# A graph network on one core: differences of running counts taken where they are read, the averaging pass in two column halves, narrow comparisons by fours

**Profile.** The page is one execution under the profiler, slowest core; times in us unless marked ns, Lnnn a source line. Parts: engine busy times, 40 slices in busy tenths (PEclk is TensorE's granted clock), DMA queues, the critical chain, the costliest instruction groups (busy, mean ns, idle before and its releaser), DMA issues. The chain is left out here.

```text
span 6207.8 us, 94099 instructions
## 1 busy us (share of the span) xinstructions
PE 4204.6 (68%) x22251; PEld 2687.4 (43%) x22252; DVE 3789.9 (61%) x8621; ACT 1432.4 (23%) x3697; POOL 1944.8 (31%) x1798
## 2 busy tenths in 40 slices
PE   2686787775866666675767547478892677726774
PEld 1244333322335555333555423345552555525663
DVE  8988877775447776635777654502206566664555
ACT  3620000111113332011333111101001444414442
POOL 1510011232017772004777000000000767507772
PEclk7965799987975666786666679789996677665555
DMA  0002101112235553043555148464551555514443
GB/s 4 0 0 106 71 32 42 63 74 77 85 134 174 169 169 78 7 174 100 173 169 167 22 155 254 123 236 164 189 212 41 165 155 152 138 40 128 132 127 73
DMA packets 370970, 709.96 MB, mean 114 GB/s; under 512 B 56684, under 2 KB 280973, under 8 KB 348301
## 3 DMA queue, kind: packets, MB, share of 16 engines
q1 hardware_dynamic: 297613, 516.21, 24.1%
q0 software_dynamic: 73216, 192.01, 11.9%
HBM read 539.62 MB, written 168.40 MB: 114 GB/s over the span
## 5 line engine op out<-in xcount | busy, mean ns | idle before, releaser
L1034 POOL DMA_INDIRECT g_e_got<-relation_table,g_e_idx x832 | 806.3, 969 | 1109.9 <-ACT g_e_idx L957 894.8
L1034 POOL DMA_INDIRECT ga_e_got<-gat_table,ga_e_idx x416 | 430.8, 1036 | 1554.6 <-ACT ga_e_idx L957 1432.1
L1667 PE MATMUL psum<-adj_hot_s,adj_hot_d 128*128 128x512 f16 (+1 forms) x2912 | 639.7, 383 | 182.6 <-issue 82.3
L1134 PE MATMUL psum<-g_e_wtd,g_e_hot 128*128 128x136 f32 x1664 | 427.7, 418 | 163.1 <-DVE g_e_wtd L1311 137.6
L1667 PEld LDWEIGHTS psum<-adj_hot_s,adj_hot_d 128*128 128x128 f16 x2912 | 280.8, 104 | 542.0 <-issue 228.2
L1034 POOL DMA_INDIRECT gb_e_got<-gat_table,gb_e_idx x416 | 400.2, 962 | 304.5 <-ACT gb_e_idx L957 191.7
L1134 PEld LDWEIGHTS psum<-g_e_wtd,g_e_hot 128*128 128x128 f32 x1664 | 346.5, 285 | 216.5 <-DVE g_acc L1324 177.1
L1649 DVE TENSOR_SCALAR adj_hot_s<-adj_wide,adj_node 128x3200 f16<-128x3200 f16 x416 | 434.8, 1045 | 0.0
L1892 PE MATMUL psum<-ggn_adj_buf,ggn_M 128*128 128x512 f32 (+1 forms) x1050 | 403.7, 547 | 2.8 <-PEq L652 2.8
L1087 PE MATMUL psum<-g_q,g_e_hot_q 128*128 x2496 | 333.6, 286 | 75.1 <-issue 44.5
L1134 PE MATMUL psum<-ga_e_wtd,ga_e_hot 128*128 128x260 f32 x832 | 327.5, 562 | 69.3 <-DVE ga_e_wtd L1311 68.0
(11 more groups left out here) (532 smaller groups left out, 8163.1 us busy)
## 6 DMA issues: line engine op xcount, KB each, us to landing
ggn_adj_buf<-adjacency_t SPq DMA_DIRECT2D x75, 1600.0 KB, 6.7
relation_table<-g_tab_out SPq DMA_DIRECT2D x50, 1024.0 KB, 3.8
adjacency<-adj_row SPq DMA_DIRECT2D x25, 1600.0 KB, 5.2
nb_a<-adjacency SPq DMA_DIRECT2D x25, 1600.0 KB, 7.4
adjacency_t<-nb_flip SPq DMA_DIRECT2D x25, 1600.0 KB, 11.6
g_e_hot_q<-by_dst_gather SPq DMA_DIRECT2D x208, 128.0 KB, 3.0
g_e_hot<-by_dst_scatter SPq DMA_DIRECT2D x52, 512.0 KB
g_e_hot_p<-by_dst_gather SPq DMA_DIRECT2D x208, 128.0 KB, 2.4
```

The lines of the kernel that those rows point to most:

```text
L1034: pool.indirect_dma_start(got[:, q, u, :], None, table[:, :], bass.IndirectOffsetOnAxis(ap=idx[:, q, u:u + 1], axis=0)).then_inc(s_got[q], 16)
L1134: pe.matmul(k.psum[:, SUM_BANK + u, 0:FW], hot[:, b, q * GRP + u, :], wtd[:, q, u, :], start=True, stop=True).then_inc(s_sum[u], 1)
L1667: last = pe.matmul(k.psum[:, b, 0:n], hot_d[:, q, :], hot_s[:, q, a:a + n], start=False, stop=False, skip_group_check=True)
```

**Starting point.**

| what | value |
| --- | --- |
| median of 3 runs (lowest, highest) | 6211.01 us (6204.02, 6223.03) |
| the profiled execution, and its span | 6209.65 us, 6207.8 us |
| busy share of the span: PE, DVE, ACT, POOL | 68%, 61%, 23%, 31% |
| build: GpSimd's subtraction (L1635), 128x3200 | 24 times, 6930 ns each, the last from 1497.5 us |
| build: store of a row block, issue to landing | 5.2 us |
| build: longest narrow comparison (L1648), while GpSimd subtracts | 5.59 us |
| build: start of a narrow comparison to start of the next operation | 0.17 us |
| averaging pass: reduction of a row block (L1787), 128x3200 | 25 times, 3488 ns each |
| averaging pass: VectorE's copies out of PSUM (L1785) | 51.9 and 3.5 us in all |
| averaging pass: DMA landing, load and store of a row block | 7.4 us, 11.6 us (medians) |
| sorting: comparison of two operands, 128x2048 (L577) | 2282 ns each |

**Reference program.**

```python
# layer 1: mean over neighbours
neigh_sum = segment_sum(user_states[edge_dst], edge_src, num_segments=n)
counts = segment_sum(ones(edge_src.shape[0]), edge_src, num_segments=n)
neigh_mean = neigh_sum / maximum(counts, 1.0)[:, None]
neigh_msg = where(counts[:, None] > 0, neigh_mean @ W_neigh.T + b_neigh, 0)
out = relu(user_states @ W_self.T + b_self + neigh_msg)
...
# layer 2: three rounds of a sum over neighbours and a gated update
m = h @ weight[i]
agg = segment_sum(m[src], dst, num_segments=n_nodes)
h = gru_cell(agg, h, w_ih, w_hh, b_ih, b_hh)
```

**Modification.**

- Placing: VectorE makes the four narrow one-hot matrices of a group in one comparison of two operands (values now in 16 bits) instead of four comparisons with a scalar; ScalarE and GpSimd wait for it.
- Build: GpSimd no longer subtracts. The running counts themselves are stored, straight from ScalarE's copies, of which there are still three buffers.
- Averaging pass: it reads running counts in 50 half row blocks, all 25 of the columns 0 to 2047 first, then all 25 of the other 1152. VectorE takes the difference of two neighbouring ones. Transposes go through the four PSUM banks that the matmuls of that half don't use, and ScalarE alone empties them.

```diff
@@ -309,10 +309,11 @@
                     for h in range(SETS):
 
                         dve.wait_ge(s_used[h], i + 1)
+                        dve.tensor_tensor(oh_p[:, h, :, :], over_mid(k.iota16[0:EP, 0:P], PER),
+                                          over_last(pcol16[:, ds(i * (SETS * PER) + h * PER, PER)], P),
+                                          ALU.is_equal).then_inc(s_oh[h], 1)
                         for u in range(PER):
                             t = ds(i * (SETS * PER) + (h * PER + u), 1)
-                            dve.tensor_scalar(oh_p[:, h, u, :], k.iota16[0:EP, 0:P], pcol[:, t], None,
-                                              ALU.is_equal).then_inc(s_oh[h], 1)
                             dve.tensor_scalar(oh_t[:, h, u, :], k.iota16[0:EP, :], tcol[:, t], None,
                                               ALU.is_equal).then_inc(s_oh[h], 1)
                 c = Chain(dve, s_d2)
@@ -332,7 +333,7 @@
                 with pe.Fori(0, ET // (SETS * PER)) as i:
                     for h in range(SETS):
                         for u in range(PER):
-                            pe.wait_ge(s_oh[h], i * (2 * PER) + (2 * u + 2))
+                            pe.wait_ge(s_oh[h], i * (PER + 1) + (u + 2))
...
                         for u in range(PER):
-                            act.wait_ge(s_oh[h], i * (2 * PER) + (2 * u + 1))
+                            act.wait_ge(s_oh[h], i * (PER + 1) + 1)
...
                     for h in range(SETS):
                         pool.wait_ge(s_used[h], i + 1)
-                        pool.wait_ge(s_oh[h], i * (2 * PER) + (2 * PER - 1))
+                        pool.wait_ge(s_oh[h], i * (PER + 1) + 1)
                         pool.nop(nofuse=True)
                         pool.tensor_tensor(put[:, h, 1, :, :], oh_p[:, h, :, :],
                                            over_last(W[:, ds(i * (SETS * PER) + h * PER, PER)], P),
...
@@ adjacency @@
         zero = sb("zero", [P, 512], F16)
...
+        s_st = [sem(f"s_st{h}") for h in range(3)]
         with nc.Block() as block:
...
-                for j in range(NT):
-                    for h in range(2):
-                        pool.wait_ge(s_cum[h], j + 2)
-                    if j >= 2:
-                        pool.wait_ge(s_st[j % 2], 16 * (j // 2))
-                    if j == 0:
-                        pool.tensor_copy(row[:, 0, :], cum[:, 0, :]).then_inc(s_row, 1)
-                    else:
-                        pool.tensor_tensor(row[:, j % 2, :], cum[:, j % 3, :], cum[:, (j - 1) % 3, :],
-                                           ALU.subtract).then_inc(s_row, 1)
...
-                    if j >= 2:
-                        act.wait_ge(s_row, j - 1)
+                    if j >= 3:
+                        act.wait_ge(s_st[j % 3], 16 * (j // 3))
                     act.activation(cum[:, j % 3, 0:half], acc[:, 0:half], ACT.Copy).then_inc(s_cum[0], 1)
                     act.activation(cum[:, j % 3, half:NP], acc[:, half:NP], ACT.Copy).then_inc(s_cum[1], 1)
 
             @block.sync
             def _(sp):
                 for j in range(NT):
-                    sp.wait_ge(s_row, j + 1)
-                    sp.dma_start(rows[j], row[:, j % 2, :]).then_inc(s_st[j % 2], 16)
-                sp.wait_ge(s_st[0], 16 * ((NT + 1) // 2))
-                sp.wait_ge(s_st[1], 16 * (NT // 2))
-
+                    for h in range(2):
+                        sp.wait_ge(s_cum[h], j + 2)
+                    sp.dma_start(rows[j], cum[:, j % 3, :]).then_inc(s_st[j % 3], 16)
+                for h in range(3):
+                    sp.wait_ge(s_st[h], 16 * ((NT + 2 - h) // 3))
...
@@ neighbours @@
     RING = 3
...
+    sides = (columns_of(NP)[:4], columns_of(NP)[4:])
+    groups = [(side, j, b, at, n) for side in range(2) for j in range(NT) for b, at, n in sides[side]]
+    before = {(side, j): i for i, (side, j, b, _, _) in reversed(list(enumerate(groups))) if b == sides[side][0][0]}
+    WB = 4 * 512
+
-        a = sb("a", [P, RING, NP], F32)
-        flip = sb("flip", [P, 2, NT, P], F32)
+        cum = sb("cum", [P, 1 + RING, WB], F32)
+        a = sb("a", [P, 2, WB], F32)
+        flip = sb("flip", [P, 2, WB // P, P], F32)
+
+        steps_of = [(side, j) for side in range(2) for j in range(NT)]
+
+        def ends(i):
+            side, j = steps_of[i]
+            return before[side, j] + len(sides[side])
+
+        def bank_of(g):
+            side, _, b, _, _ = groups[g]
+            return b + 4 if side == 0 else b - 4
+
+        def width(i):
+            return sum(n for _, _, n in sides[steps_of[i][0]])
+
...
+                def store(i):
+                    side, j = steps_of[i]
+                    at, n = sides[side][0][1], width(i)
+                    sp.wait_ge(s_act, ends(i))
                     with nc.allow_non_contiguous_dma("blocks of the transpose"):
+                        sp.dma_start(rows_t[:, at // P:(at + n) // P, j * P:(j + 1) * P],
+                                     flip[:, i % 2, 0:n // P, :]).then_inc(s_st[i % 2], 16)
+
+                for i, (side, j) in enumerate(steps_of):
+                    at, n, q = sides[side][0][1], width(i), i % (RING + 1)
+                    if i >= RING + 1:
+                        sp.wait_ge(s_a, i - RING + 1)
+                    sp.dma_start(cum[:, q, 0:n], rows[j][:, at:at + n]).then_inc(s_in[q], 16)
+                    if i >= RING:
+                        store(i - RING)
+                for i in range(2 * NT - RING, 2 * NT):
+                    store(i)
+                sp.wait_ge(s_st[0], 16 * NT)
+                sp.wait_ge(s_st[1], 16 * NT)
...
             @block.vector
             def _(dve):
                 c = Chain(dve, s_d)
-                for j in range(NT):
-                    for b, at, n in parts:
-                        if (j * C + b) % 2 == 1:
-                            empty(dve, j, b, at, n, lambda d, x: dve.tensor_copy(d, x)).then_inc(s_dve, 1)
-                    taken(dve, (j + 1) * C)
-                    c.link(dve.tensor_reduce(part[:, :], flip[:, j % 2, :, :], AX.X, ALU.add))
-                    c.link(dve.tensor_tensor(degree[:, :], degree[:, :], part[:, :], ALU.add))
+                c.link(dve.memset(degree[:, :], 0.0))
+
+                def degrees(i):
+                    side, j = steps_of[i]
+                    at, n = sides[side][0][1] // P, width(i) // P
+                    dve.wait_ge(s_act, ends(i))
+                    c.link(dve.tensor_reduce(part[:, at:at + n], flip[:, i % 2, 0:n, :], AX.X, ALU.add))
+                    c.link(dve.tensor_tensor(degree[:, at:at + n], degree[:, at:at + n], part[:, at:at + n], ALU.add))
+
+                for i, (side, j) in enumerate(steps_of):
+                    q, n = i % (RING + 1), width(i)
+                    dve.wait_ge(s_in[q], 16 * (i // (RING + 1) + 1))
+                    if i >= 2:
+                        dve.wait_ge(s_tr, ends(i - 2))
+                    if j == 0:
+                        dve.tensor_copy(a[:, i % 2, 0:n], cum[:, q, 0:n]).then_inc(s_a, 1)
+                    else:
+                        dve.tensor_tensor(a[:, i % 2, 0:n], cum[:, q, 0:n], cum[:, (i - 1) % (RING + 1), 0:n],
+                                          ALU.subtract).then_inc(s_a, 1)
+                    if i >= 2:
+                        degrees(i - 2)
+                degrees(2 * NT - 2)
+                degrees(2 * NT - 1)
...
             @block.tensor
             def _(pe):
-                for j in range(NT):
-                    q = j % RING
-                    pe.wait_ge(s_in[q], 16 * (j // RING + 1))
-                    for b, at, n in parts:
-                        pe.matmul(k.psum[:, b, 0:n], X[:, j, :], a[:, q, at:at + n], start=j == 0, stop=j == NT - 1)
-                        taken(pe, j * C + b)
-                        for u in range(n // P):
-                            last = pe.transpose(k.psum[:, 7, u * P:(u + 1) * P], a[:, q, at + u * P:at + (u + 1) * P],
-                                                k.ident[:, :])
-                        last.then_inc(s_tr, 1)
-
-            def empty(eng, j, b, at, n, copy):
-                if j >= 2:
-                    eng.wait_ge(s_st[j % 2], 16 * (j // 2))
-                    eng.wait_ge(s_d, 2 * (j - 1))
-                eng.wait_ge(s_tr, j * C + b + 1)
-                return copy(flip[:, j % 2, at // P:(at + n) // P, :], k.psum[:, 7, 0:n].rearrange("p (a b) -> p a b", b=P))
+                for g, (side, j, b, at, n) in enumerate(groups):
+                    i = side * NT + j
+                    if g == before[side, j]:
+                        pe.wait_ge(s_a, i + 1)
+                    if side == 1 and j == 0:
+                        pe.wait_ge(s_act, before[1, 0])
+                    at -= sides[side][0][1]
+                    pe.matmul(k.psum[:, b, 0:n], X[:, j, :], a[:, i % 2, at:at + n], start=j == 0, stop=j == NT - 1)
+                    if j >= 1:
```

(123 more changed lines are left out.)

**Estimate beforehand.** TensorE was taken to pace the build, TensorE and DMA to floor the averaging pass, and VectorE to be full in the placing. 6211 - 60 - 50 - 5 gave about 6096 us, range 6050 to 6145.

**Effect.** The edit saved 1.6% of the run time.

The kernel after takes 6115.6 us (median; 6107.36 to 6121.84) against 6212.24 us measured beside it: a ratio of 0.9844, 95% interval 0.9832 to 0.9856, 96.6 us less. The forecast was 6096 us, 115 us less.

The account below looks back on a forecast made before the run.

Parts of the forecast that it names:

- The build: Count matrix build: without GpSimd's subtraction TensorE's 48.9 us wait for VectorE's one-hot rows goes, copy waits stay; 60 us off.
- the end of the stage: Build: the last GpSimd subtraction, 6.9 us, also leaves the end; part of the 60 us.
- a steadier clock: Build: a little of the 60 us was to come from a steadier clock; no separate size given.
- The step that failed: Averaging pass: one PSUM bank makes TensorE wait for each copy; four in turn nearly remove that wait; pass 50 us less.
- The floor by transfers: Averaging pass: DMA share 0.80 of 325 us sets a floor of 260 us.
- The forecast of 272 us: Averaging pass: expected length after the change, about 272 us, 50 less than the 325 us taken as before.
- VectorE's forecast of 185 us busy: Averaging pass: VectorE gains 90 us of subtractions, loses 55 us of copies; near 185 us, below the floor.
- TensorE's floor of 245 us: Averaging pass: TensorE, busy 245.5 of 325 us before, sets a floor of about 245 us.
- The placing: Placing: one 512-element comparison, some 0.55 us, replaces four short ones at 0.17 us; 0.1 us per group, 5 to 10 us.
- GpSimd's multiplication goes on holding VectorE up: Placing: GpSimd's multiplication, 1344 ns, holds up one narrow comparison per group of four; this was to stay.
- The way to the slower side: Averaging pass: every step waits for an 8 us half store; 50 steps take 400 us, total near 6235 us; slower given 0.04.

**Why the prediction was right, and where its steps were not.**

The kernel went from 6212.24 to 6115.6 us. The forecast was 6096 us with a range of 6050 to 6145, and the time lies in it. The measured outcome has three main causes. Two gain: GpSimd's subtraction no longer holds up VectorE's comparisons (the build, 68.0 us less), and VectorE no longer empties PSUM between its own reductions (59.8 of the 75.9 us that the averaging pass lost). One loses: an unchanged loop of VectorE now loads its code anew in every turn (57.3 us more).

**The build, right in mechanism, near in size.** The forecast said that GpSimd's subtraction stops VectorE's comparisons, that TensorE then runs out of one-hot rows, and that its removal gives 60 us, some of it from the end of the stage and a little from a steadier clock. The stage fell from 704.4 to 636.4 us, 68.0; 7.0 of them lie behind the last copy out of PSUM (12.9 to 5.9 us), as forecast. The clock gave nothing: it was granted at 0.90 in both. With the subtraction put back into the kernel after, into a tile that nobody reads, the stage took 705.7 us and the kernel 6187.87: the subtraction itself is the cost, by being carried out beside VectorE, not the chain of copy, subtraction and store. TensorE's wait for VectorE's rows, 48.9 us before and absent after, was 60.2 us in that kernel. A held comparison of the kernel before took up to 6.27 us, somewhat longer than the 5.59 us that the table of before calls the longest. The Trainium skill's page Advanced Engine Details and Errata, section VectorE Performance Modes, says that GpSimd and those VectorE instructions that use both read ports block each other; the narrow comparison's mean of 255 ns without and 637 ns with the subtraction agrees with that.

**The averaging pass, right in direction, wrong in the step.** The step that failed reads: one PSUM bank serves all transposes, so TensorE waits for each copy, and four banks in turn remove the wait. TensorE did not wait for each copy: in the kernel before it waited 62.3 us for VectorE's and 6.9 for ScalarE's. With one bank put back into the kernel after, the pass took 270.0 us instead of 258.5, so four banks are worth 11.5 us once ScalarE alone empties. What cost was that VectorE's copies stood behind its own 3.49 us reduction, in order, and TensorE behind them. With the single change, in the kernel before, that ScalarE alone empties the bank, the pass fell from 334.4 to 274.6 us and the kernel to 6149.96. Taken in this order: 59.8 us from who empties, 4.6 from halves and subtractions on VectorE together (274.6 to 270.0, little more than the 3.4 us between two runs of the old pass), 11.5 from the banks. Neither the halves by themselves nor four banks with VectorE still emptying were tried; the second might have removed part of the same wait, so that moving the copies is shown to be enough, not to be the only way. The floor by transfers, 260 us, was right: the pass ended at 258.5 us with a DMA share of 1.02. The forecast of 272 us stayed 13.5 us above that; and it took 50 us off a stage of 325 us, where the stage, with its first load and last store, was 334.4. VectorE's forecast of 185 us busy was met (186.3). TensorE's floor of 245 us was not a floor: its busy time fell to 220.6 us, at a granted clock of 0.97 instead of 0.93. By the clock alone it would be an estimated 235 us (245.5 x 0.93 / 0.97); the rest stays open.

**The placing, right in size, by another way.** 5 to 10 us were forecast, 8.1 came. The one comparison of 512 elements costs 678 ns (676 to 691), not some 550. That GpSimd's multiplication goes on holding VectorE up was forecast and came, at another place. What it holds up moved from the narrow comparisons (443 ns in the mean before) to the wide ones (316 ns before, 512 after), and its multiplication became shorter, 1344 to 1159 ns.

**The missing term: unchanged code does not keep its time.** The sum took every stage that the diff leaves alone as it was. The second transformer layer's edge loop, 1.3 ms behind the nearest change in the program ahead of it, went from 619.0 to 676.3 us. The cause is the place of VectorE's code: the placing's comparisons by fours make its program 24 instructions shorter ahead of that loop. With that part alone in the kernel before, the loop took 676.3 us and the kernel 6262.0 instead of 6209.57 us, slower, though the placing had gained its 8 us. With twenty clears of an unused tile ahead of everything in the kernel after, the loop took 616.7 us and the kernel 6045.05. In each slow case the queue of code carried some 50 packets more than in the sound one (60 against 10). In the kernel after VectorE stood still at each of the loop's ten branches back, for up to 4.8 us at a time with nothing to wait for but the packets of code that start in these gaps; two lines of such idle time rose by 58.9 us, which is the whole loss. TensorE's granted clock, 0.58 instead of 0.62 there, a mean between its levels of 1.2 and 2.4 GHz, went down and up with the loop; the idle time leaves nothing for it to explain.

**The way to the slower side did not come.** The forecast's rival had every half store land in 8 us and every step wait for it. Half stores landed in 6.3 us in the median (3.4 to 10.2), and ScalarE did wait for them, 146.0 us in 47 waits; but a step came round in 258.5 / 50 = 5.2 us, since a buffer has two steps to come free.

All in all: -68.0 - 75.9 - 8.1 + 57.3 = -94.7 us in four stages; the medians lie 96.6 us apart and the two profiled spans 102.4. That the total came so near the forecast is in part luck: the forecast gains were 37 us too small (115 for 152), and an unforeseen loss of 57 us stands against that.

**What to carry to other kernels.**

When a diff changes the number of instructions ahead of a long loop, look at the code packets in every loop behind it, changed or not: a loop whose packets grow with its turns loads its code anew, and a few harmless instructions ahead of it move it out, though they can move another in, so all loops are to be read again. An engine that empties a shared PSUM bank should have nothing long before the copy in its own order; that was worth 59.8 us with one bank, and three more banks on top of it 11.5. And where GpSimd's operation is long beside short VectorE ones, price it by the feeder's lost time, not by GpSimd's.

**What the runs showed of the hardware.**

Edge loops of VectorE, each of 11 turns, by the instructions added to (+) or taken from (-) VectorE's program ahead of them, against the kernel before (us of the loop, packets of code in it):

| kernel | shift | layer 1 | layer 2 |
| --- | --- | --- | --- |
| before | 0 | 618.0, 9 | 619.0, 10 |
| after | -24 | 617.0, 9 | 676.3, 60 |
| before, with the placing's part alone | -24 | 617.8, 9 | 676.3, 60 |
| after, with 20 instructions | -4 | 617.5, 9 | 616.7, 10 |
| after, with 40 instructions | +16 | 679.2, 59 | 619.2, 10 |

The same shift is sound for one loop and slow for the other, so the place counts, not the number. A slow place costs 57 to 62 us in these two loops, about 5 us a turn (57.3 / 11 = 5.2), for some 50 packets of 8192 bytes, five for each of ten branches back. In the first attention layer's loop it cost 48 us (714.0 against 665.8). Which places are slow was not found. Twenty clears were chosen by a count of remainders by 128 instructions; that they came out well does not prove the count, since three of the four shifts above leave each of the two loops sound.

The Trainium skill's page Runtime: NRT & Kernel Launch, section Instruction fetch mechanics, has a rule for this: a taken branch whose target is not in the two pages of code at hand forces a fetch before the engine can go on. The runs agree with that for the loop's branch back: the longest stall falls on the first operation of the loop's body, 3.8 to 4.8 us with two packets of code in it. The Trainium skill gives the blocks in which code is refilled as 16 KiB, 256 instructions. The packets here are half of that, 8192 bytes, and do not always come in pairs (one alone between 2970.2 and 2972 us).

Also not expected: the averaging pass ran at a DMA share of 1.02 and 318 GB/s, on loads of half rows and stores of 512-byte pieces. Transfers set its length there, though a slower turn of the PSUM bank still cost it 11.5 us.
